# Other PSUM banks for the query chunks of tiles 1 to 14, in a kernel with a linear attention between two feed-forward blocks

## The chip, the cores and the metric

The kernel runs on one Trainium2 chip, the same program on all 8 cores, each with its own share of the data. A core has five engines that run their own queues of instructions and meet only at semaphores: TensorE (PE, matmuls), VectorE (DVE), ScalarE (ACT), GpSimd (POOL) and SyncE (SP, which issues transfers). The metric is the device time in microseconds (us) of the slowest core. Matmul results land in PSUM, which has eight banks here called HB0 to HB7; two neighbours form a pair, PP0 (HB0, HB1) to PP3 (HB6, HB7).

## The reference, cut to what matters

```
# x: (32, 2048, 1024) float32; each core gets 4 sequences of 2048 rows
ffn(t)  = tanh(((t @ W) @ A1) @ A2 + bias)
attn(t): Q = elu(t @ Wq + bq) + 1;  K = elu(t @ Wk + bk) + 1;  value = t @ Wv + bv
         KV = sum over the sequence of K * value;  Ksum = sum over the sequence of K
         V = Q * KV * 1 / (Q * Ksum + 1e-6);  return gelu(V @ Wo + bo)
x = x + 0.5 * ffn(layernorm(x))
x = x + attn(layernorm(x))
x = x + 0.5 * ffn(layernorm(x))
```

## The kernel before, in words

Each core has 8192 rows, cut into 16 tiles (NT) of 512 rows; a tile has four blocks of 128 rows. The three feed-forward matrices are first multiplied into one, `Mb`, so that a feed-forward block is one product with a 1024 x 1024 matrix.

The first phase goes over all tiles: first feed-forward, second layernorm, keys and values with their sums, and it puts rows and normalised rows into HBM. The second phase goes over the tiles again: queries, attention output, third layernorm, second feed-forward. The change is in the second phase alone, in its loop over k = 1 to 14. Tiles 0 and 15 have code of their own.

The order of all work is written out by hand, engine by engine, in `tensor_program`, `scalar_program`, `vector_program`, `gpsimd_program` and `sync_program`. Nothing reorders it. In an iteration k of the loop, TensorE does 16 units, in this order, which the texts call by short names:

- q0, q1, q2: `q_chunk(k, 0)` to `q_chunk(k, 2)`, the query product of tile k for 128 of the 1024 columns. Each is 8 matmuls into one bank, `qbank(k, c)`.
- f0: `ffn2(k - 1, 0)`, the second feed-forward of the tile before, for a block of 128 rows. Each is 16 matmuls into a pair, `fpair`: PP0, PP1, PP1, PP0 for f0 to f3.
- q3, q4, q5, q6, then f1, then q7, then f2 and f3.
- o0, o1, o2, o3: `o_block(k, q)`, the attention output, 16 matmuls each, into `opair`: PP3, PP2, PP1, PP3.

A bank may be written again once its reader is done. Readers are `q_out` on ScalarE (lines 841 and 842: exponential and relu of a query chunk; the second increments `a_q`, so that `a_q` of 8k + c + 1 says that chunk c of tile k is read), `bias_f` on VectorE (line 1214, reads a feed-forward pair, increments `v_bf`), and `bias_o` on VectorE (line 1193, reads an attention pair, increments `v_bo`). Each of TensorE's units waits ahead of its first matmul for those of them that its bank needs. A feed-forward unit also waits for its transposed rows `uf` (`s_u3t`; the transposing transfer is issued from ScalarE's queue at line 872), and o0 waits for each `attend` (line 1187, `v_V`).

ScalarE begins an iteration with the last gelu of the tile before (line 860), a load of its function table, and then `q_out` of q0, q1 and q2 with parts of the denominator (lines 849, 855) between. VectorE's order around the places of the change is bias_o(k - 1, 0), resid3, resid2, stats3, bias_o(k - 1, 1), bias_o(k - 1, 2), bias_o(k - 1, 3), two resid2, stats3, and then iteration k: q_feature(k, 0) (line 1172) and what follows, with bias_f(k - 1, 1) behind q_feature(k, 5).

Of the kernel before, what the change touches and what calls it, by code (L numbers as in the profile page):

```python
# [24 lines left out]
def build_program():  # L25
# [17 lines left out]
    def sb(name, cols, dt=F32):  # L43
# [31 lines left out]
    HB = [PP[i // 2][:, 512 * (i % 2): 512 * (i % 2) + 512] for i in range(8)]  # L75
# [35 lines left out]
    a_q, a_ln, a_w, a_g, a_th2 = (sem(n) for n in ("a_q", "a_ln", "a_w", "a_g", "a_th2"))  # L111
# [4 lines left out]
    v_qf, v_V, v_bo, v_y2, v_s3, v_bf, v_out, v_last = (  # L116
        sem(n) for n in ("v_qf", "v_V", "v_bo", "v_y2", "v_s3", "v_bf", "v_out", "v_last"))
# [7 lines left out]
    def opair(k, q):  # L125
        return PP[(3, 2, 0, 2)[q] if k == NT - 1 else (3, 2, 1, 3)[q]]

    def qbank(k, c):
        if k == 0:
            return HB[(0, 1, 6, 7)[c % 4]]  # L130
        if k == NT - 1:
            return HB[(3, 4, 2, 6, 4, 6, 5, 3)[c]]
        return HB[(1, 4, 6, 2, 4, 7, 1, 6)[c]]

    def attended(k):
        return U2F[0] if k == 0 else Ab[k % 2]
# [7 lines left out]
    def fpair(k, q):  # L144
        if k == NT - 2:
            return PP[(0, 3, 0, 1)[q]]
        if k == NT - 1:
            return PP[(3, 1, 0, 1)[q]]
        return PP[(0, 1, 1, 0)[q]]
# [239 lines left out]
    def tensor_program(t):  # L389
# [43 lines left out]
        def chunk_matmul(bank, w, c, fm):  # L433
            for d in range(NCH):
                ins = t.matmul(out=bank, lhsT=w[:, D * d + 128 * c: D * d + 128 * c + 128],  # L435
                               rhs=fm[:, TILE * d: TILE * d + TILE], start=(d == 0), stop=(d == NCH - 1))
            return ins
# [107 lines left out]
        def q_chunk(k, c):  # L545
            if c == 0:
                if k == 0:
                    t.wait_ge(s_q0f, 32)
                else:
                    t.wait_ge(s_u2ld[k % 2], 16 * ((k + 1) // 2))  # L550
            if 1 <= k < NT - 1:
                if c == 0:
                    if k == 1:
                        t.wait_ge(a_q, 6)
                    else:
                        t.wait_ge(v_bf, 4 * (k - 1))
                elif c == 1:
                    t.wait_ge(v_bo, 4 * (k - 1) + 2)
                elif c in (2, 5):
                    t.wait_ge(v_bo, 4 * k)  # L560
                elif c == 3:
                    t.wait_ge(v_bo, 4 * (k - 1) + 3)
                elif c == 4:
                    t.wait_ge(a_q, 8 * k + 2)
                elif c == 6:
                    t.wait_ge(v_bf, 4 * (k - 1) + 1)
                else:
                    t.wait_ge(a_q, 8 * k + 3)
            elif k == 0 and c < 4:
                t.wait_ge(v_b1, NB)  # L570
            elif k == 0:
                t.wait_ge(a_q, c - 3)
            if k == 0:
                for d in range(NCH):
                    ins = t.matmul(out=qbank(k, c), lhsT=W3[:, D * d + 128 * c: D * d + 128 * c + 128],
                                   rhs=Q0F[d // 4][:, TILE * (d % 4): TILE * (d % 4) + TILE],
                                   start=(d == 0), stop=(d == NCH - 1))
                ins.then_inc(p_q, 1)
            else:
                chunk_matmul(qbank(k, c), W3, c, U2F[k % 2]).then_inc(p_q, 1)  # L580

        def o_block(k, q):
            if k == NT - 1:
                pass
            elif q == 0:
                if k == 0:
                    t.wait_ge(s_wo, 16 * NCH)
                t.wait_ge(a_q, 8 * k + 8)
            elif q == 1:
                if k == 0:  # L590
                    t.wait_ge(a_kr, 8 * NT)
                    t.wait_ge(v_kv, 8 * NT)
                else:
                    t.wait_ge(a_q, 8 * k + 5)
                    t.wait_ge(v_bo, 4 * (k - 1) + 2)
            elif q == 2:
                if k >= 1:
                    t.wait_ge(v_bf, 4 * (k - 1) + 3)
            else:
                t.wait_ge(v_bo, 4 * k + 1)  # L600
            for h in range(2):
                for c in range(NCH):
                    if q == 0 and h == 0:
                        t.wait_ge(v_V, 8 * k + c + 1)
                    ins = t.matmul(out=opair(k, q)[:, 512 * h: 512 * h + 512],  # L605
                                   lhsT=attended(k)[:, TILE * c + 128 * q: TILE * c + 128 * q + 128],
                                   rhs=W4[:, D * c + 512 * h: D * c + 512 * h + 512],
                                   start=(c == 0), stop=(c == NCH - 1))
            ins.then_inc(p_o, 1)

        def ffn2(k, q):
            b = 4 * k + q
            if k >= NT - 2:
                pass
            elif q == 0:
                if k >= 1:
                    t.wait_ge(v_bf, 4 * k)
                t.wait_ge(a_q, 8 * (k + 1) + 1)
            elif q == 1:
                t.wait_ge(a_q, 8 * (k + 1) + 4)  # L620
            elif q == 2:
                t.wait_ge(v_bf, b)
            else:
                t.wait_ge(a_q, 8 * (k + 1) + 7)
            t.wait_ge(s_u3t[q], 16 * (k + 1))
            for h in range(2):
                for c in range(NCH):
                    ins = t.matmul(out=fpair(k, q)[:, 512 * h: 512 * h + 512], lhsT=UF[b % 4][:, 128 * c: 128 * c + 128],  # L628
                                   rhs=Mb[:, D * c + 512 * h: D * c + 512 * h + 512],
                                   start=(c == 0), stop=(c == NCH - 1))  # L630
                if b == NB - 1:
                    ins.then_inc(p_last, 1)
            if b < NB - 1:
                ins.then_inc(p_f2, 1)

        t.wait_ge(s_wk, 16)
        for j in range(NB - 4):
            k, q = j // 4, j % 4
# [7 lines left out]
            v_chunk(k, 2 * q + 1)  # L646
        t.wait_ge(s_wq, 16 * NCH)
        q_chunk(0, 0)
        for q in range(4):
            k_chunk(NT - 1, 2 * q)  # L650
            v_chunk(NT - 1, 2 * q)
            q_chunk(0, 2 * q + 1)
            k_chunk(NT - 1, 2 * q + 1)
            v_chunk(NT - 1, 2 * q + 1)
            if q < 3:
                q_chunk(0, 2 * q + 2)
        for q in range(4):
            o_block(0, q)
        for k in range(1, NT - 1):
            q_chunk(k, 0)  # L660
            q_chunk(k, 1)
            q_chunk(k, 2)
            ffn2(k - 1, 0)
            q_chunk(k, 3)
            q_chunk(k, 4)
            q_chunk(k, 5)
            q_chunk(k, 6)
            ffn2(k - 1, 1)
            q_chunk(k, 7)
            ffn2(k - 1, 2)  # L670
            ffn2(k - 1, 3)
            o_block(k, 0)
            o_block(k, 1)
            o_block(k, 2)
            o_block(k, 3)
# [42 lines left out]
    def scalar_program(a):  # L718
# [111 lines left out]
        def q_out(k, c):  # L830
            n = 8 * k + c
            a.wait_ge(p_q, n + 1)
            if k == 0:
                if c < 2:
                    a.wait_ge(v_kv, KLATE)
                else:
                    a.wait_ge(v_V, c - 1)
            else:
                a.wait_ge(v_kv, 8 * NT)
                a.wait_ge(v_V, n - 3)  # L840
            a.activation(out=ER[qslot(n)], in_=qbank(k, c), func=AF.Exp, bias=bcol["bq"][:, c:c + 1], scale=1.0)  # L841
            a.activation(out=RR[qslot(n)], in_=qbank(k, c), func=AF.Relu, bias=bcol["bq"][:, c:c + 1],  # L842
                         scale=1.0).then_inc(a_q, 1)
# [593 lines left out]
```

## Time and profile before

| what | value |
|---|---|
| time, median of 3 runs | 1441.92 us (1430.11 to 1558.1) |
| time of the profiled execution | 1430.61 us |
| its span on the slowest core (core 1) | 1428.8 us |
| spans of the 8 cores | 1424.2 to 1428.8 us |
| busy on the slowest core | PE 1396.8 us (98%), DVE 1165.9 us (82%), ACT 826.3 us (58%), POOL 366.6 us (26%) |

The span goes from the first to the last instruction of a core, and the time of the execution holds 1.8 us more. The profiled execution is 11.3 us under the median of the runs shown and 0.5 us over the fastest of them.

### The profile page before, as it was taken

The numbers are of one execution on the slowest core, as the hardware profiler recorded it, in microseconds if no ns is written. First come the engines' busy times: TensorE is split into PE (matmuls) and PEld (weight loads), VectorE is DVE, ScalarE is ACT, GpSimd is POOL, SyncE is SP. The second block draws the span as 40 slices with busy tenths as digits, with TensorE's granted clock in tenths as the row PEclk, the third lists the DMA queues.
The fourth block names the chain that finished last, engine by engine and source line by source line (L and its number), as shares of the span: only waits on it lengthen the run. The fifth ranks groups of instructions, "written<-read, shape, count | busy, mean of one in ns | idle before, by whom it ended". The sixth has DMA issues, their size and how long they took to land.

```text
span 1428.8 us, 22934 instructions; the slowest of 8 cores (1424.2 to 1428.8 us)
## 1 busy us (share of the span) xinstructions
PE 1396.8 (98%) x6488; PEld 627.8 (44%) x6488; DVE 1165.9 (82%) x2040; ACT 826.3 (58%) x1153; POOL 366.6 (26%) x410
## 2 busy tenths in 40 slices
PE   6999999999999999999999999999999999999997
PEld 2444444444444444444444444444444444444443
DVE  3687999888888888888646788888888888888888
ACT  2354545454544445454565677767767776776773
POOL 0121122222222222222001233332233333223233
PEclk9999999999999999999999999999999999999999
DMA  9979777788788888765651544554554455555425
GB/s 283 241 164 216 181 196 188 178 190 187 190 202 184 199 171 178 190 163 147 169 177 39 161 135 128 146 161 149 170 177 130 122 155 156 154 170 172 137 75 155
DMA packets 235899, 238.78 MB, mean 167 GB/s; under 512 B 196352, under 2 KB 196352, under 8 KB 229760
## 3 DMA queue, kind: packets, MB, share of 16 engines
q1 hardware_dynamic: 40256, 181.47, 37.6%
q10 hardware_dynamic: 191136, 47.47, 21.5%
q0 software_dynamic: 4384, 8.39, 4.4%
q8 instruction: 54, 0.88, 0.3%
q14 instruction: 69, 0.57, 0.1%
HBM read 114.34 MB, written 83.89 MB: 139 GB/s over the span
## 4 chain that ended last, share of the span: by engine, by line
PE 83%; DVE 4%; DMA 3%; issue 3%; ACT 3%; DVEq 2%; ACTq 1%; POOL 1%; SPq 1%; POOLq 0%
PE pp L435 38%; PE pp L605 14%; PE pp L628 14%; PE pp L459 14%; PE pp L415 2%; DMA u2f<-u 2%; DMA tr<-Wt 1%; PE pp L405 1%; DVEq L1040 1%; DVE bst L1039 1%; DVE er L1093 0%; ACT rr L842 0%; DVE xr L1074 0%; DVE bst L1038 0%; DVE er L1172 0%
## 5 line engine op out<-in xcount | busy, mean ns | idle before, releaser
L435 PE MATMUL pp<-u2f,W 128*128 128x512 bf16 x3008 | 667.5, 379 | 2.1 <-DMA u2f<-u 1.2
L435 PEld LDWEIGHTS pp<-u2f,W 128*128 128x128 bf16 x3008 | 294.0, 98 | 357.9 <-issue 3.8
L628 PE MATMUL pp<-Mb,uf 128*128 128x512 bf16 x1024 | 228.8, 379 | 5.3 <-DMA uf<-u 2.4
L459 PE MATMUL pp<-Mb,uf 128*128 128x512 bf16 x1024 | 231.6, 379 | 2.2 <-DMA uf<-u 2.2
L605 PE MATMUL pp<-W 128*128 128x512 bf16 x960 | 209.8, 379 | 0.9 <-DVE W L1187 0.9
L316 POOL TENSOR_TENSOR rs<-rs,c_mhalf 128x1 f32<-128x1 f32 x64 | 75.8, 1184 | 320.4 <-DVE rs L1054 320.3
L628 PEld LDWEIGHTS pp<-Mb,uf 128*128 128x128 bf16 x1024 | 97.8, 98 | 132.8 <-issue 19.6
L459 PEld LDWEIGHTS pp<-Mb,uf 128*128 128x128 bf16 x1024 | 99.7, 98 | 121.9 <-issue 3.7
L372 POOL TENSOR_SCALAR rs<-mv 128x1 f32<-128x1 f32 x64 | 30.0, 468 | 460.6 <-DVE mv L1041 458.7
L605 PEld LDWEIGHTS pp<-W 128*128 128x128 bf16 x960 | 93.9, 98 | 114.3 <-issue 1.4
L860 ACT ACTIVATE tr<-tr 128x1024 f32<-128x1024 f32 x64 | 67.7, 1058 | 130.7 <-DVE tr L1193 130.7
L769 ACT ACTIVATE nb<-rs 128x1 f32<-128x1 f32 x60 | 17.7, 295 | 209.3 <-issue 169.1
L797 ACT ACTIVATE er<-pp,bk_s 128x512 f32<-128x512 f32 x128 | 86.8, 678 | 89.7 <-PE pp L435 79.2
L1038 DVE BATCH_NORM_STATS2 bst<-xr 128x6 f32<-128x512 f32 x192 | 131.9, 687 | 3.7 <-DVE xr L1200 2.6
L1193 DVE TENSOR_TENSOR tr<-pp,BO 128x1024 f32<-128x1024 f32 x64 | 77.9, 1218 | 64.9 <-PE pp L605 64.9
L1039 DVE BATCH_NORM_STATS2 bst<-xr 128x6 f32<-128x512 f32 x192 | 129.7, 675 | 0.0
L325 POOL TENSOR_TENSOR rs<-rs,c_mhalf 128x1 f32<-128x1 f32 x64 | 61.2, 957 | 234.9 <-DVE rs L1087 234.9
L1172 DVE SCALAR_TENSOR_TENSOR er<-er,rr 128x512 f32<-128x512 f32 x128 | 93.1, 728 | 23.8 <-ACT rr L842 22.4
L379 POOL TENSOR_SCALAR u<-xr,rs 128x1024 bf16<-128x1024 f32 x64 | 107.4, 1678 | 16.1 <-issue 16.1
L1070 DVE TENSOR_TENSOR tr<-pp,BF 128x1024 f32<-128x1024 f32 x64 | 78.3, 1223 | 36.0 <-PE pp L459 36.0
L841 ACT ACTIVATE er<-pp,bq_s 128x512 f32<-128x512 f32 x128 | 87.9, 686 | 29.0 <-PE pp L628 10.5
L849 ACT ACTIVATE rr<-er,c_eps,Ksum 128x512 f32<-128x512 f32 x128 | 102.3, 821 | 3.1 <-DVE er L1172 1.7
(71 smaller groups left out, 1515.6 us busy)
## 6 DMA issues: line engine op xcount, KB each, us to landing
xr<-x SPq DMA_DIRECT2D x64, 512.0 KB, 5.4
y1sp<-xr SPq DMA_DIRECT2D x64, 512.0 KB, 3.9
xr<-y1sp SPq DMA_DIRECT2D x16, 2048.0 KB, 10.0
out<-xr SPq DMA_DIRECT2D x63, 512.0 KB, 2.8
u2sp<-u2f SPq DMA_DIRECT2D x16, 1024.0 KB, 7.3
u2f<-u2sp SPq DMA_DIRECT2D x15, 1024.0 KB, 12.7
xr<-A SPq DMA_DIRECT2D x16, 512.0 KB, 14.3
xr<-Wt SPq DMA_DIRECT2D x8, 256.0 KB, 11.0
```

Source lines behind the costliest of these rows:

```text
L379: g.tensor_scalar(out=U[b % 4], in0=XR[yslot(b // 4)][:, D * (b % 4): D * (b % 4) + D], scalar1=r[:, 2:3], scalar2=r[:, 1:2], op0=ALU.add, ...
L435: ins = t.matmul(out=bank, lhsT=w[:, D * d + 128 * c: D * d + 128 * c + 128], rhs=fm[:, TILE * d: TILE * d + TILE], start=(d == 0), stop=( ...
L459: ins = t.matmul(out=F1PAIR(b)[:, 512 * h: 512 * h + 512], lhsT=UF[b % 4][:, 128 * c: 128 * c + 128], rhs=Mb[:, D * c + 512 * h: D * c + 5 ...
L605: ins = t.matmul(out=opair(k, q)[:, 512 * h: 512 * h + 512], lhsT=attended(k)[:, TILE * c + 128 * q: TILE * c + 128 * q + 128], rhs=W4[:, ...
L628: ins = t.matmul(out=fpair(k, q)[:, 512 * h: 512 * h + 512], lhsT=UF[b % 4][:, 128 * c: 128 * c + 128], rhs=Mb[:, D * c + 512 * h: D * c + ...
L797: a.activation(out=ER[kslot(n)], in_=kbank(c), func=AF.Exp, bias=bcol["bk"][:, c:c + 1], scale=1.0)
L841: a.activation(out=ER[qslot(n)], in_=qbank(k, c), func=AF.Exp, bias=bcol["bq"][:, c:c + 1], scale=1.0)
L849: a.activation(out=RR[qslot(n)], in_=ER[qslot(n)], func=AF.Ln, bias=c_eps6, scale=Ksum[:, i:i + 1]).then_inc(a_ln, 1)
L1038: v.bn_stats(out=w[:, 0:6], in_=rows[:, 0:512])
L1039: v.bn_stats(out=w[:, 6:12], in_=rows[:, 512:1024])
L1070: v.tensor_tensor(out=Tr[b % 4], in0=F1PAIR(b), in1=BF, op=ALU.add).then_inc(v_b1, 1)
L1172: v.scalar_tensor_tensor(out=ER[qslot(n)], in0=ER[qslot(n)], scalar=1.0, in1=RR[qslot(n)], op0=ALU.min, op1=ALU.add).then_inc(v_qf, 1)
```

## The change

For tiles 1 to 14 the eight query chunks go to the banks 4, 5, 2, 6, 4, 7, 5, 6 in place of 1, 4, 6, 2, 4, 7, 1, 6. So none uses the pair PP0 (HB0 and HB1), which the feed-forward units f0 and f3 write. Waits follow the banks: of the loop's units, q0, q2 to q4, q6, q7, f0, f1, f3 and o1 wait for something else than before. No matmul, transfer or other instruction is added, taken away or put elsewhere, and the order on every engine is the same.

```diff
@@ qbank
-        return HB[(1, 4, 6, 2, 4, 7, 1, 6)[c]]
+        return HB[(4, 5, 2, 6, 4, 7, 5, 6)[c]]
@@ q_chunk, tiles 1 to 14
-                if c == 0:
-                    if k == 1:
-                        t.wait_ge(a_q, 6)
-                    else:
-                        t.wait_ge(v_bf, 4 * (k - 1))
-                elif c == 1:
+                if c < 2:
                     t.wait_ge(v_bo, 4 * (k - 1) + 2)
-                elif c in (2, 5):
-                    t.wait_ge(v_bo, 4 * k)
-                elif c == 3:
+                elif c == 2:
                     t.wait_ge(v_bo, 4 * (k - 1) + 3)
+                elif c in (3, 5):
+                    t.wait_ge(v_bo, 4 * k)
                 elif c == 4:
-                    t.wait_ge(a_q, 8 * k + 2)
+                    t.wait_ge(a_q, 8 * k + 1)
                 elif c == 6:
-                    t.wait_ge(v_bf, 4 * (k - 1) + 1)
+                    t.wait_ge(a_q, 8 * k + 2)
                 else:
-                    t.wait_ge(a_q, 8 * k + 3)
+                    t.wait_ge(a_q, 8 * k + 4)
@@ o_block, q == 1
-                    t.wait_ge(a_q, 8 * k + 5)
-                    t.wait_ge(v_bo, 4 * (k - 1) + 2)
+                    t.wait_ge(a_q, 8 * k + 7)
@@ ffn2(k, q), here called with k - 1
             elif q == 0:
                 if k >= 1:
                     t.wait_ge(v_bf, 4 * k)
-                t.wait_ge(a_q, 8 * (k + 1) + 1)
+                else:
+                    t.wait_ge(a_q, 6)
             elif q == 1:
-                t.wait_ge(a_q, 8 * (k + 1) + 4)
+                t.wait_ge(a_q, 8 * (k + 1) + 3)
             elif q == 2:
                 t.wait_ge(v_bf, b)
             else:
-                t.wait_ge(a_q, 8 * (k + 1) + 7)
+                t.wait_ge(v_bf, b - 2)
```

TensorE's queue in the program before, from q0 to f0 of tile 2. `pp0` to `pp3` are the pairs, so a query chunk in HB1 reads `pp0`, one in HB4 `pp2` and one in HB6 `pp3`; a row with a wait is a unit's first matmul, and the row under it the rest of the unit.

```order
L435 MATMUL pp0<-u2f0,W3 128x512 [waits s_u2ld0,v_bf]
L435 MATMUL pp0<-u2f0,W3 128x512 x7
L435 MATMUL pp2<-u2f0,W3 128x512 [waits v_bo]
L435 MATMUL pp2<-u2f0,W3 128x512 x7
L435 MATMUL pp3<-u2f0,W3 128x512 [waits v_bo]
L435 MATMUL pp3<-u2f0,W3 128x512 x7
L628 MATMUL pp0<-Mb,uf0 128x512 [waits v_bf,a_q,s_u3t0]
```

The same place on TensorE in the changed program (its line 623 is line 628 of before).

```order
L435 MATMUL pp2<-u2f0,W3 128x512 [waits s_u2ld0,v_bo]
L435 MATMUL pp2<-u2f0,W3 128x512 x7
L435 MATMUL pp2<-u2f0,W3 128x512 [waits v_bo]
L435 MATMUL pp2<-u2f0,W3 128x512 x7
L435 MATMUL pp1<-u2f0,W3 128x512 [waits v_bo]
L435 MATMUL pp1<-u2f0,W3 128x512 x7
L623 MATMUL pp0<-Mb,uf0 128x512 [waits v_bf,s_u3t0]
```

The three chunks moved from pp0, pp2 and pp3 to pp2, pp2 and pp1, and f0 no longer waits for `a_q`.

TensorE's queue before, from q6 to f3 of tile 2.

```order
L435 MATMUL pp0<-u2f0,W3 128x512 [waits v_bf]
L435 MATMUL pp0<-u2f0,W3 128x512 x7
L628 MATMUL pp1<-Mb,uf1 128x512 [waits a_q,s_u3t1]
L628 MATMUL pp1<-Mb,uf1 128x512 x15
L435 MATMUL pp3<-u2f0,W3 128x512 [waits a_q]
L435 MATMUL pp3<-u2f0,W3 128x512 x7
L628 MATMUL pp1<-Mb,uf2 128x512 [waits v_bf,s_u3t2]
L628 MATMUL pp1<-Mb,uf2 128x512 x15
L628 MATMUL pp0<-Mb,uf3 128x512 [waits a_q,s_u3t3]
```

The same place on TensorE in the changed program.

```order
L435 MATMUL pp2<-u2f0,W3 128x512 [waits a_q]
L435 MATMUL pp2<-u2f0,W3 128x512 x7
L623 MATMUL pp1<-Mb,uf1 128x512 [waits a_q,s_u3t1]
L623 MATMUL pp1<-Mb,uf1 128x512 x15
L435 MATMUL pp3<-u2f0,W3 128x512 [waits a_q]
L435 MATMUL pp3<-u2f0,W3 128x512 x7
L623 MATMUL pp1<-Mb,uf2 128x512 [waits v_bf,s_u3t2]
L623 MATMUL pp1<-Mb,uf2 128x512 x15
L623 MATMUL pp0<-Mb,uf3 128x512 [waits v_bf,s_u3t3]
```

The chunk q6 moved from pp0 to pp2 and waits for `a_q` in place of `v_bf`; f3 waits for `v_bf` in place of `a_q`; f2 waits as before.

## Rows read from the trace of the kernel before

**Rows 1.** The page's head, and busy time by engine.

```profile
span 1428.8 us, 22934 instructions; the slowest of 8 cores (1424.2 to 1428.8 us)
PE 1396.8 (98%) x6488; PEld 627.8 (44%) x6488; DVE 1165.9 (82%) x2040; ACT 826.3 (58%) x1153; POOL 366.6 (26%) x410
```

**Rows 2.** Busy time in one stretch, the loop over tiles 1 to 14.

```profile
core 1: us, PE busy (x) PEld busy (x) DVE busy (x) ACT busy (x) POOL busy (x), PEclk, DMA share, GB/s
775.26:1362.03 586.77, 583.80 (x2690) 260.94 (x2688) 492.01 (x613) 421.89 (x589) 188.48 (x225) 1.00 0.50 149
```

**Rows 3.** Timeline of PE, tile 7: start us, length us, what, [idle before].

```profile
1027.04 5.34 PE L435 MATMUL pp<-u2f,W 128*128 128x512 bf16 x24
1032.52 3.61 PE L628 MATMUL pp<-Mb,uf 128*128 128x512 bf16 x16
1035.97 7.07 PE L435 MATMUL pp<-u2f,W 128*128 128x512 bf16 x32
1042.87 3.62 PE L628 MATMUL pp<-Mb,uf 128*128 128x512 bf16 x16
1046.33 1.89 PE L435 MATMUL pp<-u2f,W 128*128 128x512 bf16 x8
1048.15 7.07 PE L628 MATMUL pp<-Mb,uf 128*128 128x512 bf16 x32
1055.05 13.98 PE L605 MATMUL pp<-W 128*128 128x512 bf16 x64
1068.86 5.34 PE L435 MATMUL pp<-u2f,W 128*128 128x512 bf16 x24
```

**Rows 4.** Timeline of PE, first units of tile 1 and of tile 14.

```profile
775.26 5.34 PE L435 MATMUL pp<-u2f,W 128*128 128x512 bf16 x24
781.55 3.61 PE L628 MATMUL pp<-Mb,uf 128*128 128x512 bf16 x16 [0.94 <-ACT rr L842]
...
1319.96 5.34 PE L435 MATMUL pp<-u2f,W 128*128 128x512 bf16 x24
1325.53 3.61 PE L628 MATMUL pp<-Mb,uf 128*128 128x512 bf16 x16 [0.23 <-issue]
```

**Rows 5.** Timeline of ACT, tile 7 (L842 ends the reading of a chunk).

```profile
1028.63 1.06 ACT L860 ACTIVATE tr<-tr 128x1024 f32<-128x1024 f32 x1 [2.40 <-DVE tr L1193]
1029.70 1.28 ACT L841 ACT_TABLE_LOAD   x1
1031.00 0.69 ACT L841 ACTIVATE er<-pp,bq_s 128x512 f32<-128x512 f32 x1
1031.59 0.68 ACT L842 ACTIVATE rr<-pp,bq_s 128x512 f32<-128x512 f32 x1
...
1032.73 0.70 ACT L842 ACTIVATE rr<-pp,bq_s 128x512 f32<-128x512 f32 x1
...
1039.80 0.68 ACT L842 ACTIVATE rr<-pp,bq_s 128x512 f32<-128x512 f32 x1
```

**Rows 6.** Timeline of DVE, tile 7: bias_o (L1193), bias_f (L1214).

```profile
1022.31 1.20 DVE L1193 TENSOR_TENSOR tr<-pp,BO 128x1024 f32<-128x1024 f32 x1
...
1027.31 1.23 DVE L1193 TENSOR_TENSOR tr<-pp,BO 128x1024 f32<-128x1024 f32 x1 [2.23 <-PE pp L605]
...
1046.66 1.23 DVE L1214 TENSOR_TENSOR W<-pp,BF 128x1024 f32<-128x1024 f32 x1 [0.64 <-PE pp L628]
```

**Rows 7.** Timeline of DVE ahead of tile 1, and bias_f(7, 1) in tile 8.

```profile
771.81 2.33 DVE L1193 TENSOR_TENSOR tr<-pp,BO 128x1024 f32<-128x1024 f32 x2
...
1088.49 1.22 DVE L1214 TENSOR_TENSOR W<-pp,BF 128x1024 f32<-128x1024 f32 x1
```

**Rows 8.** Line 872 in the window 1025 to 1026: the transposing transfer for f0 of tile 7.

```profile
L872 ACTq DMA_TRANSPOSE uf<-u x1: 1233/1233/1233, 1025.4 to 1025.4; - x1
DMA to landing us min/median/max: 4.6/4.6/4.6
```

**Rows 9.** Waits of DVE in the loop: engine line <- released by: us in total, times, longest.

```profile
DVE W L1214 <- PE pp L628: 10.7, 14, 1.6
```

More of the change, by code:

```diff
@@ L551, in q_chunk @@
             if 1 <= k < NT - 1:
-                if c == 0:
-                    if k == 1:
-                        t.wait_ge(a_q, 6)
-                    else:
-                        t.wait_ge(v_bf, 4 * (k - 1))
-                elif c == 1:
+                if c < 2:
                     t.wait_ge(v_bo, 4 * (k - 1) + 2)
-                elif c in (2, 5):
+                elif c == 2:
+                    t.wait_ge(v_bo, 4 * (k - 1) + 3)
+                elif c in (3, 5):
                     t.wait_ge(v_bo, 4 * k)
-                elif c == 3:
-                    t.wait_ge(v_bo, 4 * (k - 1) + 3)
                 elif c == 4:
+                    t.wait_ge(a_q, 8 * k + 1)
+                elif c == 6:
                     t.wait_ge(a_q, 8 * k + 2)
-                elif c == 6:
-                    t.wait_ge(v_bf, 4 * (k - 1) + 1)
                 else:
-                    t.wait_ge(a_q, 8 * k + 3)
+                    t.wait_ge(a_q, 8 * k + 4)
             elif k == 0 and c < 4:
```

## The prediction

> **What bounds the kernel now.** I read the page's busy times first: TensorE is busy 1396.8 us of 1428.8 us, VectorE 1165.9 us, ScalarE 826.3 us [rows 1]. So only time in which TensorE does not start a matmul can be won. The windows say how much of that lies where the change is: the loop over tiles 1 to 14 takes 586.77 us with 583.80 us busy, at a granted clock of 1.00 [rows 2]. "Busy" hides small gaps, since a matmul's modelled end reaches past the start of the next one, so the timeline of TensorE has to be read by its starts. The 64 matmuls of o0 to o3 start at 1055.05 and the next tile starts at 1068.86: 13.81 / 64 = 0.2158 us each, with no gap [rows 3]. At this pace the loop's 14 x 192 = 2688 matmuls would take 580.1 us, so all the gaps of the loop together are 586.8 - 580.1 = 6.7 us. This is the ceiling on any gain from waits in the loop, 0.5% of the time.
>
> Where are they? In tile 7, by starts [rows 3]:
> - q0 to q2: 1032.52 - 1027.04 = 5.48 us, for 24 x 0.2158 = 5.18 us of work: **a gap of 0.30 us ahead of f0**.
> - f0: 1035.97 - 1032.52 = 3.45 us for 16 matmuls, no gap. q3 to q6: 6.90 us for 32, no gap. f1: 3.46 us, none.
> - q7: 1048.15 - 1046.33 = 1.82 us for 8 matmuls (1.73 us): a gap of 0.09 us ahead of f2.
> - f2, f3: 6.90 us for 32, none.
>
> In tile 1 the gap ahead of f0 is 781.55 - 775.26 - 5.18 = 1.11 us, in tile 14 it is 1325.53 - 1319.96 - 5.18 = 0.39 us [rows 4]. I take 0.30 us, tile 7's, for each of the 13 tiles behind the first. With 14 x 0.09 us at f2 that makes 1.11 + 3.90 + 1.26 = 6.3 of the 6.7 us.
>
> **What ends the gap ahead of f0.** f0 writes the pair HB0 and HB1, and q0 was put into HB1 only three units earlier. So f0 waits for `a_q` of q0, that is for both reads of q0 on ScalarE. ScalarE comes to q0 late: the last gelu of the tile before starts at 1028.63, a table load follows, then q0's exponential, and q0's relu ends at 1031.59 + 0.68 = 1032.27 [rows 5]. f0 starts at 1032.52, 0.25 us behind it. The same lag stands at f2, which waits for VectorE's bias_f(6, 1): it ends at 1046.66 + 1.23 = 1047.89, f2 starts at 1048.15, 0.26 us later [rows 3, 6]. So 0.25 us is the time from the end of a releaser to the first matmul, and both gaps are true waits. In tile 1 the profile names the releaser itself, line 842 [rows 4].
>
> **The change part by part.**
>
> *f0's wait for q0 goes.* What is late next? f0 still needs the bias_f of f3 in the tile before (ahead of bias_o(6, 1) in VectorE's queue, so done by 1022.31, 10 us earlier [rows 6]) and its transposed rows. These were issued at 1025.4 and landed 4.6 us later, at 1030.0 [rows 8]; f0 could start at 1027.04 + 5.18 = 1032.22, with 2.2 us to spare. Nothing else waits there, so the whole gap goes: 1.11 us in tile 1 and 0.30 us in each of 13 tiles, 1.11 + 3.90 = **5.0 us**.
>
> *New or changed waits.* For each I take the end of what it now waits for, in tile 7, and the start of the unit [rows 3, 5, 6]; the difference is its margin, of which 0.25 us is the lag above, and up to 0.30 us is used up when TensorE comes earlier.
> - q0 (HB4) waits for bias_o(6, 1), which ends at 1022.31 + 1.20 = 1023.51; q0 starts at 1027.04: 3.5 us. Ahead of tile 1 the two bias_o start at 771.81 and take 2.33 us together, so the first ends at about 773.0 and q0 starts at 775.26: 2.2 us [rows 4, 7]. q1 waited for the same already.
> - q2 (HB2) now waits for bias_o(6, 2), which comes ahead of bias_o(6, 3) in VectorE's queue, and that starts at 1027.31; q2 starts at 1027.04 + 3.45 = 1030.49. Over 3 us, and more than before, as q2 used to wait for bias_o(6, 3), done at 1028.54.
> - q3 (HB6) waits for that one: 1035.97 - 1028.54 = 7.4 us.
> - q4 (HB4) waits for q0's reads, 1032.27, and starts at 1035.97 + 1.73 = 1037.70: 5.4 us. q6 (HB5) waits for q1's, 1032.73 + 0.70 = 1033.43, and starts at 1041.15: 7.7 us.
> - f1 (PP1) now waits for q2's reads in place of q3's. q3's relu ends at 1039.80 + 0.68 = 1040.48, 2.4 us ahead of f1's start at 1042.87. q2's is earlier still. So this wait is looser.
> - q7 (HB6) waits for q3's reads: 1046.33 - 1040.48 = 5.8 us.
> - f3 (PP0) waits for bias_f(6, 0), which stands ahead of bias_f(6, 1) in VectorE's queue, so it is done by 1046.66; f3 starts at 1048.15 + 3.45 = 1051.60: 4.9 us at least. o1 waits for q6's reads in place of q4's; o0, one unit earlier, waits for q7's already, so it can't be late.
>
> None comes into play: cost **0 us**. One wait fewer at f0 (from tile 2 on) and at o1 costs or gives nothing by itself, since units with a satisfied wait show no gap (f0 to q3, q6 to f1) [rows 3]. A matmul that writes HB5 in place of HB1 has no row of its own; its bounds are the pace with no gap in every kind of unit, 0.2158 us [rows 3], so 0 from both sides.
>
> Here a rule of the Trainium skill speaks against the change. Perfetto Trace Analysis, section Matmul Optimizations, wants all 8 PSUM banks in use, so that work can overlap; the changed loop keeps its query chunks off two of them. By that rule some unit would now wait for its bank to be read; the margins above say that none does, and the sum by them stays as it is.
>
> *f2's wait stays.* f2 needs bias_f(k - 1, 1), which needs f1, with only q7 between. VectorE waits for f1 with 0.64 us of idle time in tile 7 [rows 6]; over the 14 tiles these idle times add to 10.7 us, the longest 1.6 us [rows 9], a mean of 0.7 us. When f1 ends 0.30 us earlier, VectorE is ready for it and f2 comes earlier too. In tile 8 there was no such idle time (1088.49, no bracket [rows 7]): there VectorE was just late, and the 0.30 us may be lost. I take 0.3 us off for it, so the gain is 5.0 - 0.3 = **4.7 us**.
>
> *Behind f2.* ScalarE's work from q0 to q7 is not released by f0, so it keeps its place while TensorE moves up by 0.3 us; it is tied to o3 of the tile before again at each tile, so the shift does not add up. o0's margins are far above 0.3 us, since TensorE shows no gap there [rows 3].
>
> **The sum.** The profiled execution had 1430.6 us, 1.8 us over its span: 1430.6 - 4.7 = 1425.9, so **1426 us**. The median of the runs shown is 11.3 us above the profiled one and the fastest 0.5 us below, so a median of other runs can lie up to some 11 us over my sum without the change doing it.
>
> **The rivals.**
> - *The gap moves to f2.* If VectorE reaches bias_f(k - 1, 1) as late as before, TensorE wins 0.30 us at f0 and waits it out at f2. For it: tile 8, and VectorE's 84% in the loop (492.01 of 586.77 us [rows 2]). Against it: 10.7 us of idle time there against 3.9 us of shift [rows 9]. In tile 1 the idle time is the longest, 1.6 us, so its 1.11 us stay won: 1430.6 - 1.1 = 1429.5 us.
> - *The change doesn't do what it says.* If f0 was held by its transposed rows and not by q0, the gap stays: 1430.6 us. Against it: the rows had landed 2.5 us ahead of f0's start, and the lag behind line 842 is that of f2 [rows 3, 5, 8].
> - *The other side: q0's new wait on bias_o(k - 1, 1).* Ahead of it VectorE's queue holds bias_o(k - 1, 0), resid3, resid2 and stats3 of a block, which wait for a gelu on ScalarE. If they slip, q0 waits, and with q0 all of TensorE. Usable margin: 3.5 - 0.25 = 3.3 us a tile (2.0 us at tile 1). A slip of s costs 14 x (s - 3.3) us; it eats the gain of 4.7 us from s = 3.6 us on, at s = 4.3 us it gives 1425.9 + 14.0 = 1440 us, and for 2% (28.6 us over the time before, 33.3 us in all) s must be 5.7 us in every tile. Against it: q1 has had the same wait one unit (1.73 us) later and shows no gap [rows 3], and nothing in VectorE's queue ahead of it changes. That a bank short of readers holds up a query chunk (the skill's rule above) would look alike, most likely at q7 with its 5.8 us, at the same price beyond its margin.
>
> **How the numbers follow.** The forecast gets 0.82, the gap at f2 0.10, no effect 0.03, the other side 0.05. Low end: the fastest run shown less the ceiling, 1430.1 - 6.7 = 1423.4, less 1 to 2 us for runs that differ, 1422. High end: the other side's 1440, which also covers the forecast plus the 11.3 us by which the median shown lies over the profile (1437), and the second case with it (1441): 1441. About 2% is what a measurement of this kernel can tell from no change. 2% is 28.6 us and all gaps of the loop are 6.7 us, so faster by over 2% gets 0.01; slower needs a slip of 5.7 us in every tile, 0.02; within 2%, 0.97.
>
> **What would show it.** Right: in the changed kernel's timeline of TensorE, f0 starts 5.18 to 5.20 us behind q0 in tile 1 as in the others, no bracket there, and tile 7 takes 41.5 us from q0 to q0 in place of 41.82; the loop takes 582 us in place of 586.8; f2 stays 1.82 us behind q7 in most tiles. Second case: 5.2 us at f0 but over 2.1 us from q7 to f2. Other side: a gap ahead of q0, released by line 1188 (1193 before), or ahead of q7 or q4, released by the relu of ScalarE. The prediction would be wrong if o0 or f2 showed gaps of their own, from work on VectorE or ScalarE that I hold to be tied to o3 and isn't.

## The result, and the profile after

The changed kernel is **faster by 0.4%**: median 1426.3 us (1424.67 to 1650.42, 13 runs) against 1431.55 us (1429.47 to 1709.48, 13 runs) of the kernel before, ratio 0.9957 with a 95% interval of 0.9941 to 0.9974. So it lies within 2% of the time before, the outcome that got 0.97. The runs over 1500 us, three of the kernel before and one of the changed kernel, are left out of the ratio; in the changed kernel's, four cores of one die had a granted clock of 0.848 to 0.863. The profiled execution took 1425.63 us against 1430.61.

The head of the changed kernel's page, with the row of busy times. It answers to [rows 1].

```profile
span 1423.8 us, 22907 instructions; the slowest of 8 cores (1418.7 to 1423.8 us)
PE 1394.1 (98%) x6488; PEld 628.5 (44%) x6488; DVE 1164.2 (82%) x2040; ACT 825.7 (58%) x1153; POOL 368.4 (26%) x410
```

The span is 5.0 us shorter. The window of the loop over tiles 1 to 14, on the slowest core, here core 3, says that all of it came from there (the two executions reached the loop within 0.2 us of each other); it answers to [rows 2].

```profile
core 3: us, PE busy (x) PEld busy (x) DVE busy (x) ACT busy (x) POOL busy (x), PEclk, DMA share, GB/s
775.49:1357.09 581.60, 581.54 (x2690) 262.02 (x2689) 490.02 (x613) 421.16 (x589) 188.59 (x225) 1.00 0.50 150
```

The loop began at 775.5 us, as before (775.3), and took 581.6 us in place of 586.8: 5.2 us less. TensorE's timeline of tile 7 (lines 599 and 623 are 605 and 628 of before) answers to [rows 3].

```profile
1024.64 5.34 PE L435 MATMUL pp<-u2f,W 128*128 128x512 bf16 x24
1029.82 3.62 PE L623 MATMUL pp<-Mb,uf 128*128 128x512 bf16 x16
1033.28 7.07 PE L435 MATMUL pp<-u2f,W 128*128 128x512 bf16 x32
1040.18 3.62 PE L623 MATMUL pp<-Mb,uf 128*128 128x512 bf16 x16
1043.64 1.89 PE L435 MATMUL pp<-u2f,W 128*128 128x512 bf16 x8
1045.45 7.07 PE L623 MATMUL pp<-Mb,uf 128*128 128x512 bf16 x32
1052.36 13.98 PE L599 MATMUL pp<-W 128*128 128x512 bf16 x64
1066.17 1.03 PE L435 MATMUL pp<-u2f,W 128*128 128x512 bf16 x4
```

Read the starts. f0 follows q0 by 1029.82 - 1024.64 = 5.18 us, which is 24 matmuls and no gap. q7 to f2 is 1.81 us, so its gap of 0.09 us is still there. The tile takes 41.53 us in place of 41.82. Tile 1, whose rows answer to [rows 4], lost its whole gap of 1.11 us and the bracket with it: 780.67 - 775.49 = 5.18 us.

```profile
775.49 5.34 PE L435 MATMUL pp<-u2f,W 128*128 128x512 bf16 x24
780.67 3.62 PE L623 MATMUL pp<-Mb,uf 128*128 128x512 bf16 x16
```

ScalarE in tile 7 (L837 is L842 of before), the rows that answer to [rows 5]:

```profile
1026.23 1.06 ACT L855 ACTIVATE tr<-tr 128x1024 f32<-128x1024 f32 x1 [2.40 <-DVE tr L1188]
1027.31 1.28 ACT L836 ACT_TABLE_LOAD   x1
1028.60 0.69 ACT L836 ACTIVATE er<-pp,bq_s 128x512 f32<-128x512 f32 x1
1029.19 0.68 ACT L837 ACTIVATE rr<-pp,bq_s 128x512 f32<-128x512 f32 x1
```

Relative to q0, nothing moved on ScalarE: q0's relu ends at 1029.87, as before 5.23 us behind the start of q0. But f0 no longer waits for it and starts at 1029.82, 0.05 us ahead of its end. VectorE has less idle time ahead of bias_f(k - 1, 1) (L1209): in tile 7 0.35 us in place of 0.64, and over the loop 4.5 us in 10 tiles in place of 10.7 in 14. The first row answers to [rows 6], the second, of the waits, to [rows 9].

```profile
1043.97 1.22 DVE L1209 TENSOR_TENSOR W<-pp,BF 128x1024 f32<-128x1024 f32 x1 [0.35 <-PE pp L623]
```

```profile
DVE W L1209 <- PE pp L623: 4.5, 10, 1.1
```

### The profile page after: what moved, and what is told of

Read it like the earlier page. It is cut to its first block, busy times and chain, and to the rows that moved or that the text cites. A ratio compares the mean times of both kernels' runs of the same rounds, so it can differ in the third digit from the quotient of the medians.

```text
span 1423.8 us, 22907 instructions; the slowest of 8 cores (1418.7 to 1423.8 us)
## 1 busy us (share of the span) xinstructions
PE 1394.1 (98%) x6488; PEld 628.5 (44%) x6488; DVE 1164.2 (82%) x2040; ACT 825.7 (58%) x1153; POOL 368.4 (26%) x410
## 4 chain that ended last, share of the span: by engine, by line
PE 82%; DMA 5%; DVE 4%; issue 3%; ACT 2%; DVEq 2%; SPq 1%; ACTq 1%; POOL 1%; POOLq 0%
PE pp L435 39%; PE pp L599 15%; PE pp L623 14%; PE pp L459 14%; DMA u2f<-u 2%; DMA xr<-A 1%; DVEq L1035 1%; DMA xr<-Wt 1%; PE pp L415 1%; DVE bst L1034 1%; DVE er L1088 0%; DVE xr L1069 0%; DVE bst L1033 0%; DVE er L1167 0%; ACT rr L837 0%
## 5 line engine op out<-in xcount | busy, mean ns | idle before, releaser
L1095 DVE SCALAR_TENSOR_TENSOR rr<-pp,er 128x512 f32<-128x512 f32 x128 | 88.5, 692 | 18.7 <-issue 0.5
```

Source lines behind the costliest of these rows:

```text
L1095: v.scalar_tensor_tensor(out=RR[kslot(n)], in0=vbank(c), scalar=1.0, in1=ER[kslot(n)], op0=ALU.mult, op1=ALU.mult, accum_out=KVP[:, n:n + ...
```

## The experiments

The gap that the change removed is clear from the trace. Open were: whether the wait or the banks did it, whether all eight chunks were needed, how much room VectorE has at f2, what a wait that ends too late costs at q0, and whether the number of banks that the query chunks use matters as such. Summed from start to start over the loop, the gaps at each place can be told apart to 0.1 us, and the loops of one kernel lie within 1.2 us of each other on all cores and executions read; the time of whole runs varies by some 5 us from one to the next, with what happens ahead of the loop. So the verdicts rest on the loop, read on the cores whose clock stayed at 0.998 or above if nothing else is said; two of the eight cores (0 and 6) lack records and are left out.

| kernel | loop, us | gaps ahead of f0, f2, us | ratio to before (95%) |
|---|---|---|---|
| before | 586.4 to 586.8 | 5.1, 1.5 | |
| changed | 581.6 to 582.0 | 0, 1.6 | 0.9957 (0.9941 to 0.9974) |
| changed, again | 581.6 to 582.7 | 0, 2.0 | 0.9967 (0.9944 to 0.999) |
| f0's wait put back | 586.3 to 586.4 | 5.0, 1.3 | 0.9992 (0.997 to 1.0014) |
| q0 alone moved | 581.4 to 581.8 | 0, 1.4 | 0.9966 (0.9943 to 0.999) |
| query chunks in four banks | 581.5 to 582.2 | 0, 1.7 | 0.9964 (0.9947 to 0.9981) |
| f2 and f3 exchange pairs, both times | 580.2 to 580.5 | 0, 0 | 0.9966, again 0.9952 (0.9929 to 0.9975) |
| f2's waits in other order | 580.2 to 581.0 | 0, 0.3 | 0.9956 (0.993 to 0.9981) |
| before, f0's waits in other order | 584.8 to 585.1 | 3.5, 1.4 | 0.9984 (0.9955 to 1.0013) |
| more VectorE work at f2 | 583.6 to 584.5 | 0, 4.0 | 1.0004 (0.9988 to 1.002) |
| q0 waits longer | 602.7 | 0, 1.3; ahead of q0: 21.3 | 1.0139 (1.0087 to 1.0191) |

**The wait put back, the banks as changed.**

```diff
 ffn2, q == 0
-                else:
-                    t.wait_ge(a_q, 6)
+                t.wait_ge(a_q, 8 * (k + 1) + 1)
```

> The changed kernel with one line put back: f0 (the first feed-forward unit of a tile) again waits for both reads of q0, though q0 no longer stands in f0's pair; the banks stay as changed. Theory A, the wait for ScalarE's late reading of q0 is the whole gain: f0 starts 5.48 us behind q0 in tile 7 as before the change (5.18 in the changed kernel), over 6.2 us in tile 1, the loop over tiles 1 to 14 takes 586.8 us and the time is that of before, 1430.6 us by the profile, ratio to before 0.999 to 1.001. Rival B, the other banks themselves do it (a pair that is written by feed-forward units alone): the gain of 5 us stays, ratio about 0.9965.

TensorE's timeline of tile 7 on the slowest core (L622 is f0):

```profile
1027.12 5.34 PE L435 MATMUL pp<-u2f,W 128*128 128x512 bf16 x24
1032.60 3.61 PE L622 MATMUL pp<-Mb,uf 128*128 128x512 bf16 x16
```

5.48 us from q0 to f0 and a loop of 586.3 to 586.4 us (586.5 on this core): the gap is back to the hundredth, with all chunks in their new banks. Theory A holds, and the banks as such do nothing that the loop shows.

**q0 alone moved.**

```diff
-        return HB[(1, 4, 6, 2, 4, 7, 1, 6)[c]]
+        return HB[(5, 4, 6, 2, 4, 7, 1, 6)[c]]
 (q0 waits for bias_o(k - 1, 1); f0 no longer for q0)
```

> The kernel before with one query chunk moved: q0 of tiles 1 to 14 goes to HB5 and waits for bias_o(k - 1, 1), and f0 no longer waits for q0. q6 stays in HB1, the other chunks and waits stay as before. Theory A: the whole gain of the change is q0's leaving the first feed-forward pair, the other seven chunks add nothing: loop 582 us, time 1425.6 us by the profile, ratio 0.9965. Rival: f3's wait for q6, f1's for q3 or q2's for bias_o(k - 1, 3) (all looser in the full change) come into play once TensorE is 0.3 us early; then part of the gap comes back ahead of one of them, and the time lies between 1426 and 1430 us.

On core 3, TensorE in tile 7, from q0:

```profile
1026.77 5.34 PE L435 MATMUL pp<-u2f,W 128*128 128x512 bf16 x24
1031.95 3.62 PE L624 MATMUL pp<-Mb,uf 128*128 128x512 bf16 x16
```

5.18 us from q0 to f0. The loop took 581.4 to 581.8 us: this is the whole gain, and the ratio of 0.9966 is the one expected. The profiled execution took 1427.76 us, inside the rival's range, but not by a gap in the loop: its slowest core reached the loop at 777.66 us, 2.2 us later than that of the changed kernel. q6 may stay in the pair, and the tighter waits of f1, f3 and q2 never came into play.

**Four banks for the query chunks.**

```diff
-        return HB[(4, 5, 2, 6, 4, 7, 5, 6)[c]]
+        return HB[(4, 5, 2, 6, 4, 5, 6, 4)[c]]
 (q5 waits for q1's reads, q6 for q3's, q7 for q4's, o0 for q6's, o1 for q7's)
```

> The changed kernel with its query chunks in four banks in place of five: 4, 5, 2, 6, 4, 5, 6, 4, HB7 no longer used by a query chunk. q5 waits for q1's reads, q6 for q3's, q7 for q4's, o0 for q6's, o1 for q7's. Theory A, only the margin between a reader's end and the unit counts: q6 has the smallest, 1041.15 - 0.30 - 1040.48 = 0.37 us against a lag of 0.25 us, so no gap or one under 0.1 us a tile; time as the changed kernel within 1.5 us, 1425.6 to 1427. Rival, fewer banks in use cost time as such (the Trainium skill's rule that all 8 should be in use): gaps ahead of several query chunks, time of before (1430.6) or above.

Tile 7 on its slowest core, core 7, of TensorE, from q0, and of ScalarE the relu of q3 (L839):

```profile
1023.96 5.34 PE L435 MATMUL pp<-u2f,W 128*128 128x512 bf16 x24
1029.16 3.61 PE L625 MATMUL pp<-Mb,uf 128*128 128x512 bf16 x16
1032.61 7.07 PE L435 MATMUL pp<-u2f,W 128*128 128x512 bf16 x32
1039.52 3.62 PE L625 MATMUL pp<-Mb,uf 128*128 128x512 bf16 x16
```

```profile
1036.72 0.68 ACT L839 ACTIVATE rr<-pp,bq_s 128x512 f32<-128x512 f32 x1
```

q3 to q6 take 6.91 us: no gap, though q6, at 1032.61 + 5.18 = 1037.79, comes only 0.39 us behind the end of q3's relu (1037.40), the margin forecast (0.37). So the number of banks that the query chunks use does not set the time here; what counts is whether a bank's reader is done before the next writer's turn. The rule of the Trainium skill that the prediction named (Perfetto Trace Analysis, Matmul Optimizations: all 8 banks in use) is not put to the test by this: the feed-forward and attention units write the other banks, so in every kernel here the units together use all eight, and no run leaves one unused.

**q0 waits too long.**

```diff
                 if c < 2:
-                    t.wait_ge(v_bo, 4 * (k - 1) + 2)
+                    t.wait_ge(v_bo, 4 * k)
```

> The changed kernel, but q0 waits for bias_o(k - 1, 3) in place of bias_o(k - 1, 1). This makes the rival of the other side real: q0's wait comes 1.5 us too late. In tile 7 of before, bias_o(k - 1, 3) ends at 1028.54 and q0 started at 1027.04; with the lag of 0.25 us q0 would start at 1028.79, 1.75 us late. Theory A, TensorE pays such a wait one to one in every tile: 14 x 1.75 = 24.5 us, loop 606 us, time 1425.6 + 24.5 = 1450 us. Rival, part of it is given back since VectorE and ScalarE catch up and the gap at f2 closes: 14 x 0.1 = 1.4 us less, 1448.7 us, and no 0.09 us ahead of f2. A second rival: TensorE's wait makes the next tile's wait shorter, well under 14 x 1.75, below 1440 us.

On core 2, bias_o(7, 3) on VectorE, and q0 of tile 8 on TensorE:

```profile
1081.48 1.23 DVE L1188 TENSOR_TENSOR tr<-pp,BO 128x1024 f32<-128x1024 f32 x1 [2.23 <-PE pp L599]
```

```profile
1067.39 13.98 PE L599 MATMUL pp<-W 128*128 128x512 bf16 x64
1082.85 2.32 PE L435 MATMUL pp<-u2f,W 128*128 128x512 bf16 x10 [1.48 <-DVE tr L1188]
```

q0 comes 1082.85 - 1067.39 - 13.81 = 1.65 us late, in every tile (13 gaps in the loop, one ahead of it; 21.3 us in the loop, some 23 in all). TensorE pays one to one and hardly anything is given back: the gap at f2 stays 0.09 us in most tiles, and its sum is 1.3 us against 1.6. The time, 1451.7 us in the profiled execution and 1453.2 us as the median of four, is near the 1450 forecast. But the price a tile was 1.65 us, not 1.75: VectorE ended at 1082.71 and q0 started 0.14 us behind it, not 0.25. This difference is what the last two experiments, on the order of waits, are about.

**More work on VectorE ahead of f2's reader.**

```diff
             q_feature(k, 5)
+            v.bn_stats(out=junk[:, 0:6], in_=BF[:, 0:512])
             if k >= 1:
                 bias_f(k - 1, 1)
```

> The changed kernel with one more VectorE operation in every tile, a BATCH_NORM_STATS2 on 128x512 (0.68 us) whose result nobody uses, ahead of bias_f(k - 1, 1). It measures how much room VectorE has at f2, on which the prediction's term of 4.7 us rests. Idle time ahead of bias_f(k - 1, 1) was 0.64 us in tile 7 before the change and should be 0.64 - 0.30 = 0.34 us in the changed kernel. Theory A: 0.60 us more work (start to start) makes bias_f 0.26 us late, so f2 starts 1.82 + 0.26 = 2.08 us behind q7 in most tiles and the loop takes 12 x 0.26 = 3 us more (tiles 1 and 12 have room for it): about 1429 us. Rival, VectorE has more room since its work ahead of f2 moved up with TensorE: no change, 1425.6 us. Other rival, the late bias_f also delays attend and o0: over 1435 us.

On core 4, tile 7: VectorE's added operation and bias_f, then q7 and f2 on TensorE:

```profile
1041.90 0.68 DVE L1287 BATCH_NORM_STATS2 junk<-BF 128x6 f32<-128x512 f32 x1
1042.51 1.20 DVE L1210 TENSOR_TENSOR W<-pp,BF 128x1024 f32<-128x1024 f32 x1
```

```profile
1041.98 1.89 PE L436 MATMUL pp<-u2f,W 128*128 128x512 bf16 x8
1044.06 7.07 PE L624 MATMUL pp<-Mb,uf 128*128 128x512 bf16 x32 [0.19 <-issue]
```

The same in tile 6:

```profile
1000.21 0.68 DVE L1287 BATCH_NORM_STATS2 junk<-BF 128x6 f32<-128x512 f32 x1
1000.82 1.20 DVE L1210 TENSOR_TENSOR W<-pp,BF 128x1024 f32<-128x1024 f32 x1
```

```profile
1000.29 1.89 PE L436 MATMUL pp<-u2f,W 128*128 128x512 bf16 x8
1002.27 7.07 PE L624 MATMUL pp<-Mb,uf 128*128 128x512 bf16 x32
```

In tile 7 f2 comes 2.08 us behind q7, the value forecast, but this is chance: its lag behind the end of bias_f is 0.35 us there, where most tiles have 0.26. In tile 6, as in most tiles, it comes 1.98 us behind q7, 0.16 us later than in the changed kernel. bias_f starts 0.53 us behind q7 in both, against 1043.97 - 1043.64 = 0.33 us in tile 7 of the changed kernel and 0.34 in most of its tiles. So 0.60 us of work made bias_f some 0.18 us late and not 0.26, and VectorE has about 0.42 us left at this place in most tiles. That is 0.07 us more than the idle time of 0.35 us: VectorE's rows overlap by as much when nothing holds them up (the added operation is 0.68 us long, and bias_f starts 0.61 us behind its start), so an idle time understates the room by that.

The loop took 583.6 to 584.5 us on cores 1, 4, 5 and 7, whose clock stayed up, against 581.6 to 582.0, some 2.3 us more, where 3 us were forecast. Elsewhere it cost nothing: no gap at o0. The ratio, 1.0004, is above what the loop gives. The clock is the likely reason, but this is not shown: in the nine runs of the ratio the slowest core had a mean clock of 0.993 to 0.998, and in the profiled execution cores 2 and 3 took some 7 and 8 us more for the loop than the other four (last section). The added work need not be the cause, as the runs of the kernel before beside it were longer too, 1434.99 us median, with clocks of single cores down to 0.991.

**f2 and f3 exchange their pairs.**

```diff
-        return PP[(0, 1, 1, 0)[q]]
+        return PP[(0, 1, 0, 1)[q]]
 (f2 waits for bias_f(k - 1, 0), f3 for bias_f(k - 1, 1), o2 for f3's reader)
```

> The changed kernel with the pairs of f2 and f3 exchanged: f0 to f3 write PP0, PP1, PP0, PP1, so that f2 waits for bias_f(k - 1, 0), done long before, and f3 for bias_f(k - 1, 1) with the whole of f2 (3.45 us) between. o2 (PP1) then waits for f3's reader. Theory: the last gap in the loop, 0.09 us ahead of f2 in most tiles and up to 0.3 in some, goes, and nothing takes its place: q7 to f2 1.73 us in place of 1.82, loop 580.3 us in place of 581.7, time 1.5 us under the changed kernel, about 1424.1 us, ratio to before 0.9955. Rival: f3 or o2 now waits for VectorE, which is at bias_f(k - 1, 2) and (k - 1, 3) just ahead of o0: a gap ahead of o2, time as the changed kernel or above.

The first time, the ratio (0.9966, 0.994 to 0.9992) didn't tell this kernel from the changed one. So it ran again, beside the changed kernel.

> The changed kernel itself once more, unedited, to be compared on one chip with the three that follow: loop over tiles 1 to 14 of 581.6 to 582.0 us, ratio to before 0.9957 to 0.997.

> The kernel with the pairs of f2 and f3 exchanged, a second time, beside the changed kernel on the same chip, since its first times did not tell the two apart. Theory: no gap is left in the loop (580.2 us, 1.5 us under the changed kernel), so the median span of its cores lies 1.5 us under that of the changed kernel, ratio to before about 0.9955. Rival: the pace without a gap does not show in the time.

Tile 7 on core 1 of the second run, q7 and f2:

```profile
1041.88 1.89 PE L435 MATMUL pp<-u2f,W 128*128 128x512 bf16 x8
1043.61 7.07 PE L623 MATMUL pp<-Mb,uf 128*128 128x512 bf16 x32
```

1.73 us: no gap. The loop is 580.16 us on four of six cores (580.3 and 580.7 on two others), the pace of 2688 matmuls without one gap; none of the six has a gap at f2 or o2. The median of the runs is 1425.71 us against 1427.47 of the changed kernel on the same chip, 1.8 us lower where 1.5 was expected; the intervals of the ratios (0.9952 and 0.9967) overlap, so the time alone does not show it.

**The order of a unit's waits.** In the changed kernel f2's waits, and in the kernel before f0's, were put so that the late one stands last.

```diff
 changed kernel, f2
+                t.wait_ge(s_u3t[q], 16 * (k + 1))
                 t.wait_ge(v_bf, b)
-            t.wait_ge(s_u3t[q], 16 * (k + 1))
 (taken away for f2 alone)
 kernel before, f0
+                t.wait_ge(s_u3t[q], 16 * (k + 1))
                 t.wait_ge(a_q, 8 * (k + 1) + 1)
-            t.wait_ge(s_u3t[q], 16 * (k + 1))
 (taken away for f0 alone)
```

> The changed kernel with the two waits of f2 in the other order: the wait for its transposed rows (long done) first, the wait for bias_f(k - 1, 1) (the late one) last. f2 started 0.26 us behind bias_f's end, but with q0 held up by a wait that stood last, q0 started 0.14 us behind the releaser's end. Theory: a wait that stands behind the late one costs 0.11 us of its own, so f2's lag falls from 0.26 to 0.14 or 0.15 us and the gap of 0.09 us ahead of f2 is gone in most tiles: gaps ahead of f2 0.3 us or less in sum in place of 1.5, loop 580.4 us, time about 1424.4 us. Rival: the lag belongs to the unit (its pair, its weights from uf) and not to the order of its waits: nothing changes, loop 581.7 us.

> The kernel before with the waits of f0 in another order: bias_f, transposed rows, and the wait for q0's reads (the late one) last; before, the transposed rows stood last. Banks as before. Theory: f0's lag behind q0's relu falls from 0.25 to 0.14 or 0.15 us, so its gap falls from 0.30 to 0.19 us in 13 tiles and from 1.11 to 1.0 us in tile 1: loop 586.6 - 1.5 = 585.1 us, time about 1429.1 us. Rival: order does nothing, loop 586.6 us, 1430.6 us.

The changed kernel with f2's waits exchanged, core 3: bias_f(6, 1) on VectorE, q7 and f2 on TensorE.

```profile
1038.72 1.22 DVE L1211 TENSOR_TENSOR W<-pp,BF 128x1024 f32<-128x1024 f32 x1 [0.35 <-PE pp L625]
```

```profile
1038.38 1.89 PE L435 MATMUL pp<-u2f,W 128*128 128x512 bf16 x8
1040.10 7.07 PE L625 MATMUL pp<-Mb,uf 128*128 128x512 bf16 x32
```

The kernel before with f0's waits exchanged, core 5: q0's relu on ScalarE, q0 and f0 on TensorE.

```profile
1031.44 0.68 ACT L844 ACTIVATE rr<-pp,bq_s 128x512 f32<-128x512 f32 x1
```

```profile
1026.89 5.34 PE L435 MATMUL pp<-u2f,W 128*128 128x512 bf16 x24
1032.26 3.61 PE L630 MATMUL pp<-Mb,uf 128*128 128x512 bf16 x16
```

f2 starts 1040.10 - 1039.94 = 0.16 us behind its releaser (0.26 before), and 1.72 us behind q7, without a gap. f0 starts 1032.26 - 1032.12 = 0.14 us behind its own (0.25 before), and its gap is 5.37 - 5.18 = 0.19 us. The loops are 580.2 to 581.0 us and 584.8 to 585.1 us, about as the theory gave (580.4, 585.1). In the first, three of six cores have next to no gap at f2, and three have 0.5 to 0.8 us in one or two tiles, over the 0.3 us expected. A satisfied wait that stands behind a late one costs TensorE 0.10 to 0.11 us; the same wait ahead of it shows no cost. The satisfied wait was the one for the transposed rows in both; whether others cost the same is not shown. The times can't carry this: the interval of 0.9984 (0.9955 to 1.0013) holds 1, and that of 0.9956 (0.993 to 0.9981) overlaps with that of the changed kernel on the same chip, 0.9967.

## Why the prediction was right, and which steps were off

- *The ceiling and the place of the gaps.* The loop's excess, of which f0 had most: confirmed. Without any gap the loop is 580.2 us, forecast 580.1, so the excess is 6.6 us in place of 6.7.
- *The gap at f0 is the wait for ScalarE's late reading of q0.* Shown: with that wait alone put back it returns to the hundredth, and moving q0 alone removes it.
- *5.0 us won at f0, 0.3 us lost at f2.* The first term holds: the gaps ahead of f0 sum to 5.1 us on the mean of six cores, and all of it went. The second, the deduction for VectorE, was taken from one tile whose VectorE had no idle time. The gaps ahead of f2 sum to 1.5 us before on the mean of the six cores, and to 1.6 and 2.0 us in the two executions of the changed kernel, so 0.1 and 0.5 us were lost there, in single tiles that differ from core to core (up to 0.6 us in one). The loop gained 5.2 us from slowest core to slowest core, 4.4 to 5.1 us core by core, and 4.9 and 4.5 us on the mean of the six in the two executions. These lie on both sides of the 4.7 forecast, and that it falls between them is partly luck.
- *Margins of the new waits.* All held; the smallest that was made on purpose, 0.39 us at q6, still showed no gap. One reason was weak: that o0's margins are "far above 0.3 us" does not follow from there being no gap. No gap means a margin of zero or more. The statement is true all the same, and a trace can show it: in the changed kernel's tile 7 o0 starts at 1052.36, and its eighth matmul at 1052.36 + 7 x 0.2158 = 1053.87, 1.55 us behind the end (1052.32) of the last `attend`, which it needs. The row holds the last two:

```profile
1050.90 1.42 DVE L1182 SCALAR_TENSOR_TENSOR W<-er,KV,rr 128x512 bf16<-128x512 f32 x2
```

- *VectorE's room at f2.* 0.64 us less 0.30 was forecast as idle time, and 0.35 us measured; but the room is 0.42 us, as 0.60 us of added work made bias_f 0.18 us late and f2 0.16 us in most tiles.
- *The lag of 0.25 us.* Read rightly, explained wrongly. It was taken for the time from a releaser to a matmul; 0.14 to 0.16 us of it is that, and 0.10 to 0.11 us is the next wait in the list. The forecast didn't hang on it, but the price of the rival at q0 did: 1.65 us a tile where the lag of 0.25 gave 1.75. And it hid a cheaper edit: in the kernel before, exchanging two waits gives 1.6 us of the gap at f0 back (5.1 to 3.5 us) with no bank touched.
- *The rivals.* None came true. A late wait at q0, made on purpose, costs one to one beyond its margin, as priced. The rival of too few banks rested on a wrong reading of the change: of the two banks of PP0 the query chunks had used only HB1, and they got HB5 in its place. They stood in five banks before (1, 2, 4, 6, 7) and stand in five now (2, 4, 5, 6, 7).
- *The time.* 1426 us forecast, 1426.3 measured; the ratio of 0.9957 is 6.2 us on 1430.6 (3.7 to 8.4), so it agrees with the 5 us of the traces and can't separate 4.7 from 5.2. That the median came within 0.3 us of the forecast is luck, as whole runs of one kernel vary by some 5 us.

## What to carry to other kernels

On an engine that is busy 98%, sum the starts of its instructions over the loop and subtract the pace without gaps: that is the ceiling for every edit of waits, and a repeated gap names its releaser by the lag behind the releaser's end. Choose buffers so that a unit's buffer was last read well before its turn, and compare ends and starts, not numbers of buffers. Put the wait that comes last by the trace last in the unit's list.

## What was not expected of the hardware

Two waits ahead of one matmul are not one: a satisfied wait for the transposed rows behind a late wait added 0.10 to 0.11 us (0.25 and 0.26 us of lag fell to 0.14 and 0.16).

In the execution with more VectorE work, two neighbouring cores showed a granted clock of 0.81 in nine stretches of about 4 to 7 us in the loop, at the same times within 0.2 us, each counted from its core's start. These are two of them on core 3, with the columns of the loop's row above; the clock is the third number from the end:

```profile
896.51:902.16 5.65, 5.65 (x23) 2.34 (x22) 2.19 (x3) 2.12 (x2) 1.84 (x3) 0.81 1.02 272
1022.48:1026.74 4.26, 4.26 (x18) 1.80 (x17) 2.21 (x2) 2.12 (x2) 2.21 (x4) 0.81 0.85 246
```

TensorE was busy throughout. The loop took 592.4 us on core 3 and 590.9 us on core 2, with core spans of 1434.8 and 1433.6 us against 1421.8 to 1425.1 us on the other six. It was not this kernel alone: in the execution with the longer wait at q0, cores 0 and 1 had two such stretches, of 3.9 and 6.7 us. What lowers the clock there stays open.
